# Fused tokenizer, decay mixer and top-2 MoE: the 23 chunks routed in five groups in place of four

**Profile.** The page is one execution under the profiler, slowest core; times in us unless marked ns, Lnnn a source line. Parts: engine busy times, 40 slices in busy tenths (PEclk is TensorE's granted clock), DMA queues, the critical chain, the costliest instruction groups (busy, mean ns, idle before and its releaser), DMA issues. The chain is left out here.

```text
span 755.0 us, 12584 instructions
## 1 busy us (share of the span) xinstructions
PE 539.1 (71%) x3196; PEld 484.7 (64%) x3196; DVE 461.1 (61%) x1935; ACT 234.6 (31%) x644; POOL 451.9 (60%) x485
## 2 busy tenths in 40 slices
PE   2694567673887887679996898779996975989200
PEld 2683456672777686568885887668886864978100
DVE  4676787567465666846875556846645671676322
ACT  2511322202344333333443342324332331434000
POOL 6512376615477773446776666436777775777674
PEclk9797557665698876779997787879989897999655
DMA  7298100110866642196785665178887875999221
GB/s 146 50 305 237 33 26 24 35 29 26 297 206 205 189 145 71 42 312 196 238 260 154 202 203 167 49 241 284 277 264 235 256 233 187 374 343 322 91 80 63
DMA packets 91613, 133.97 MB, mean 177 GB/s; under 512 B 15538, under 2 KB 62890, under 8 KB 91542
## 3 DMA queue, kind: packets, MB, share of 16 engines
q1 hardware_dynamic: 79542, 110.41, 47.2%
q0 software_dynamic: 11520, 22.35, 9.4%
q10 hardware_dynamic: 480, 0.41, 0.4%
HBM read 97.02 MB, written 39.76 MB: 181 GB/s over the span
## 5 line engine op out<-in xcount | busy, mean ns | idle before, releaser
L1107 POOL DMA_INDIRECT xbuf<-x,pos x180 | 184.9, 1027 | 108.7 <-DVE pos L1429 52.8
L671 PE MATMUL gu<-space 128*128 128x256 f32 (+1 forms) x1032 | 233.9, 368 | 10.5 <-DVE space L1610 10.5
L1121 POOL DMA_INDIRECT gat<-ybuf,ypos x180 | 178.7, 993 | 63.4 <-issue 54.5
L1610 DVE SCALAR_TENSOR_TENSOR space<-gu,space 128x256 f32<-128x256 f32 (+1 forms) x258 | 106.6, 418 | 167.3 <-ACT space L999 95.6
L999 ACT ACTIVATE space<-gu,space 128x256 f32<-128x256 f32 (+1 forms) x258 | 109.6, 426 | 284.0 <-PE gu L671 280.0
L671 PEld LDWEIGHTS gu<-space 128*128 128x128 f32 x1032 | 178.0, 215 | 28.5 <-DVE space L1610 12.7
L671 PE MATMUL dn<-space 128*128 128x128 f32 x796 | 127.1, 303 | 23.4 <-DVE space L1610 23.2
L671 PEld LDWEIGHTS dn<-space 128*128 128x128 f32 x796 | 118.6, 216 | 33.8 <-DVE space L1610 29.5
L1055 POOL TENSOR_TENSOR rs<-ve,nhalf 128x4 f32<-128x4 f32 (+2 forms) x39 | 40.6, 1041 | 48.7 <-DVE ve L1344 45.3
L843 PE MATMUL xTp<-cst,space 128*128 128x128 f32 x199 | 48.8, 306 | 24.2 <-DMA space<-xbuf 20.6
L671 PE MATMUL mx<-mixT,yT 128*128 128x128 f32 x128 | 33.7, 422 | 26.1 <-DVE rank L1418 15.5
(11 more groups left out here) (205 smaller groups left out, 696.9 us busy)
## 6 DMA issues: line engine op xcount, KB each, us to landing
space<-wall SPq DMA_DIRECT2D x129, 450.0 KB, 4.8
space<-xbuf SPq DMA_DIRECT2D x70, 128.0 KB
ybuf<-space SPq DMA_DIRECT2D x70, 128.0 KB
xt<-in_txt_dram SPq DMA_DIRECT2D x16, 256.0 KB, 4.9
xbuf<-zero_rows SPq DMA_DIRECT2D x4, 1024.0 KB, 11.3
out_dram<-gat SPq DMA_DIRECT2D x16, 256.0 KB
space<-xbuf SPq DMA_DIRECT2D x59, 64.0 KB
ybuf<-space SPq DMA_DIRECT2D x59, 64.0 KB
```

The costliest lines, as they stand in the source:

```text
L671: return nc.tensor.matmul(o, l, r, start=a, stop=z_)
L1107: nc.gpsimd.indirect_dma_start(out=xbuf, out_offset=bass.IndirectOffsetOnAxis(pos[0:p, c:c + 1], 0), in_=x2[n % NX2][0:p, m // 2 * D:(m // ...
L1121: nc.gpsimd.indirect_dma_start(out=gat[b][0:p, (k * W4 + j) * D:(k * W4 + j + 1) * D], out_offset=None, in_=ybuf[g], in_offset=bass.Indire ...
L1610: V.scalar_tensor_tensor(hid[q % 4][:, 0:cols(k)], gu_ps[q % 3][:, SLOT:SLOT + cols(k)], wts[k % NW][:, W_B + HT + t:W_B + HT + t + 1], si ...
```

**Old kernel.**

| | before |
|---|---|
| time, median of 3 runs | 759.77 us (757.37 to 762.56) |
| the profiled execution | 756.8 us, span 755.0 us |
| TensorE (PE) busy | 539.1 us, 71% |
| VectorE (DVE) busy | 461.1 us, 61% |
| GpSimd (POOL) busy | 451.9 us, 60% |
| ScalarE (ACT) busy | 234.6 us, 31% |
| granted clock of TensorE, mean | 0.8 |

**Computes.**

```python
h = tok_ref(x, gamma, beta, W, b)                  # (16, 169, 128)
h = jnp.concatenate([h, txt], axis=1)              # (16, 681, 128)
h = h + attn_ref(_layernorm(h), log_decay, mix_w, mix_b)
...
    y = p_t[None] * jnp.cumsum(p_s[None] * x, axis=1)
    return y @ mix_w.T + mix_b
...
h = h + ffn_ref(_layernorm(h), Wg, Wgu, bgu, Wd, bd)
...
    topw, topi = jax.lax.top_k(xf @ Wg, 2)
    topw = jax.nn.softmax(topw, axis=-1)
    comb = comb.at[jnp.arange(N)[:, None], topi].add(topw)
    gu = jnp.einsum('nd,edh->enh', xf, Wgu) + bgu[:, None, :]   # (8, N, 512)
    g, u = jnp.split(gu, 2, axis=-1)
    h = jax.nn.silu(g) * u
    eo = jnp.einsum('enh,ehd->end', h, Wd) + bd[:, None, :]
    out = jnp.einsum('end,ne->nd', eo, comb)
```

**Patch.** Only the list of groups is different. Everything that is worked out from it follows: the number of tokens, units and tiles of each group, the slots in which tiles and gathers stand, the sizes of `xbuf`, `ybuf` and the tables. By the formulas of the kernel:

| group of chunks | tokens | units of 128 rows | tiles of 256 + 128 rows | slots for the tiles |
|---|---|---|---|---|
| before 0-3 | 1760 | 35 | 10 + 15 | 128 |
| before 4-11 | 3504 | 62 | 24 + 14 | 112 |
| before 12-18 | 3584 | 63 | 24 + 15 | 64 |
| before 19-22 | 2048 | 39 | 12 + 15 | 39 |
| after 0-3 | 1760 | 35 | 10 + 15 | 80 |
| after 4-8 | 2368 | 44 | 15 + 14 | 80 |
| after 9-13 | 2160 | 41 | 13 + 15 | 80 |
| after 14-18 | 2560 | 47 | 16 + 15 | 64 |
| after 19-22 | 2048 | 39 | 12 + 15 | 39 |

The sums are 199 units in 129 tiles before, 206 units in 140 tiles after.

```diff
@@ -64,7 +64,7 @@
 SLOT = 256
 SUB = SLOT // P
 SHIFT = 7
-GROUPS = [(0, 4), (4, 12), (12, 19), (19, 23)]
+GROUPS = [(0, 4), (4, 9), (9, 14), (14, 19), (19, 23)]
```

**After the run.** Slower: a run takes 0.99% more time than it did.

| | before | after |
|---|---|---|
| time, median (lowest to highest) | 761.16 us (757.37 to 763.09), 4 runs | 768.31 us (766.88 to 769.45), 4 runs |
| ratio to before, 95% interval | | 1.0099 (1.0052 to 1.0146) |
| the profiled execution | 756.8 us, span 755.0 us | 766.9 us, span 765.1 us |
| expert units, tiles | 199, 129 | 206, 140 |

The account below looks back on a forecast made before the run. TensorE was taken to bound every stage with tiles, not tightly, with GpSimd close behind in the third. Terms: 760 + 30 - 26 - 2 + 4 = 766, less 2 us for early idle time, gives 764 us, range 749 to 779.

Parts of the forecast that it names:

- three near-equal outcomes: Whole kernel: chances 0.29 faster by over 1%, 0.34 within 1%, 0.37 slower by over 1%.
- The balance of early and late: Early 15 iterations grow by 30 us, the new turn adds 4 us; the third stage loses 26 us.
- the last stage: Last group's stage: same 39 units of TensorE work, gathers fall from 56 to 40; it may lose 2 us.
- the tail: End of the kernel: the tail of 32 gathers stays.
- The price of a turn: At the added turn of a group: a hole of about 4 us, from the waits for the first tile's rows.
- The price of a unit: Early 15 iterations: 120 units in place of 97, each at 1.3 us, so 23 x 1.3 = 30 us more.
- The prediction's own way to the other side: Early stages, TensorE idle 28 of 133 us at a low clock: extra units cost 0.7 us each, time 750 us.
- The slope between stages: Time per added unit: 1.9 us between the first two stages, judged too steep, and 1.3 us between the next, taken early.
- The gathers moved early: Early 15 iterations: their growth of 30 us was counted from units alone, with no term for gathers.
- The late gain: Third stage: 16 units and 24 gathers go, TensorE and GpSimd fall together, minus 16 x 1.6 = 26 us.

**Why the time came out inside the range, and which steps were wrong.**

The forecast was 764 us (749 to 779), with slower by over 1% as the likeliest of three near-equal outcomes. Measured were 768.3 us, 0.99% over the kernel before, which is just inside the second likeliest, within 1%. The number is right in part by luck: one term was too large, one too small and one missing, as told below, and these errors cancelled.

**Main cause.** A turn from one group of chunks to the next makes VectorE work out the tables of the tiles and the places of the results: 39 small operations of 9.1 us in sum, in the middle of the steps that norm, route and place the next chunks. The change has one more turn. That work alone, put into the kernel of before, made it 1.0113 times as long (1.0034 to 1.0193; 8.6 us by the ratio, 5.4 us by the medians), and 7 us of that stood at the place where it was put in. The same work alone, left out of the changed kernel, brought that to 1.0022 of before (0.9983 to 1.0061). The whole change is 1.0099. The rest of the change nets to about nothing. One thing is not shown: the trace without the tables puts only 2.4 us of its 6.6 us shorter span at the turn itself, since there TensorE's matmuls (17.4 us of 20.3) then fill the iteration.

**The balance of early and late.** The prediction moved 16 units (of 128 rows of expert work each) and 24 gathers out of the last stage but one for 26 us, and paid 32 us for it early, with 7 added units and the turn in that sum. The traces show 24 us late and 35 us early. Both sums held to 3 us, and so did the last stage (2 us forecast, 3 us found) and the tail, taken as unchanged (2.5 us longer).

**The price of a turn: wrong.** It was put at 4 us, read from TensorE's waits for the first tile's rows. That hole is real and free: a drain and refill of the tiles put alone into the kernel before made TensorE wait for 6 us and gave a ratio of 0.9956 (0.9911 to 1.0001), since the next iteration caught up. What costs is the table work of VectorE, which the prediction did not name: the interval between two chunks grew from 15.4 to 21.0 us when it alone was added. Over the whole kernel the term was 5 to 9 us, and it sat on another engine.

**The price of a unit: wrong for the added ones and too high for the moved ones.** The 7 extra units were counted at 1.3 us each, 9 us. Seven units added alone to the first group cost 2 us (ratio 1.0028, 0.9983 to 1.0073), and with seven taken out of the changed kernel the median fell by 2.6 us only, still 1.013 (1.008 to 1.018) of before. The prediction's own way to the other side, that early idle time takes units in, was true of these. The 16 moved units were counted at 1.3 us each too, 21 us; in a kernel with four groups that end at chunks 4, 14, 19 and 23, which moves the same 16 units without a turn or a gather more in the early part, that part took 7 us more than before (316.6 against 309.6), 0.4 us each. The slope between stages that gave 1.3 us had the gathers and whatever else differs between the stages in it too.

**The gathers moved early: a term put at nothing.** The number of gathers is the same before and after, 180. The prediction credited the 24 and 16 that leave the last two stages and left out that these 40 go into the early part, which has 72 in place of 32. Against the kernel that moves 16 units alone, the changed kernel's early part takes 28 us more, for 7 units, one turn and these 40 gathers. With 2 us for the units and 2 to 7 for the turn, an estimate for the gathers is 19 to 24 us, about what the overpriced units had been given. No run moved the gathers alone.

**The late gain: right size, half the reason.** It was read as both engines falling together. In the kernel with groups that end at 4, 14, 19 and 23, which has the same 47 units in this stage but 76 gathers in place of 36, the three iterations between chunks 19 and 22 took 114.3 us against 84.0, while TensorE ran the same matmuls. The kernel before, with 63 units and 60 gathers, took 101.7 us. GpSimd's operations in these stretches are 57, 70 and 80, and each further one cost 1.3 to 1.4 us, although the kernel with 80 had 80 matmuls fewer than the one with 70. So the number of operations on GpSimd, most of them indirect DMAs, goes with the length of that stage in all three, and the units do not: with the gathers left as they were, 16 fewer units would have gained little. Whether the units have a share with 36 gathers, where TensorE was busy for 70.8 us of the 84.0 and GpSimd for 54.4, no run took apart. (The prediction counted 64 gathers in that stage where there are 60 before and 36 after; the difference of 24 it used is right.)

**What stays open.** The split of the early 35 us is by subtraction and not by a run: 7 us for the moved units, 2 us for the added ones, and 26 us for the turn and the 40 gathers together. The iteration behind each turn is long too (26.8 us behind the new one, 14.7 before), and without the tables it still took 27.2 us; no run took that apart.

On the small operations the Trainium skill, in "VectorE: DVE Perf Modes", section "The TRN2 errata — SBUF-src ops pay a fixed extra latency per instruction", says that each operation pays a fixed cost whatever its size, and that only large tiles dilute it; its formula for adding two f32 tensors, (N + 151) cycles at 0.96 GHz, which it measured at 512 and 2048 elements, gives as an estimate 0.17 us at 8 elements, 0.28 at 120 and 0.82 at 640. The trace agrees: 128x8 operations took 0.17 us, a 1x8 took 0.15, a 1x120 took 0.27 and the 128x640 ones 0.82.

**What to carry to other kernels.**

Before cutting work into more groups, list what every group pays once, on every engine, and look for the engine that is fullest in that stretch; a hole on the engine that is busiest over the span may be free while 39 tiny operations on another are not. When work moves from one stage to another, follow every engine's share of it to where it goes: here the gathers that left the late stages came back early. Price a term by adding it alone to the kernel before: a slope between stages mixes everything that differs between them. In a balance of large terms (35 us against 24 here), a small fixed term can decide the sign.

**What the runs showed that was not expected.**

- Seven more tiles of 128 rows, with 7 x 450 KB of weights to load, cost about 2 us (ratio 1.0028) in a stage where TensorE had been busy for 105 of 133 us.
- Six microseconds of forced waiting of TensorE in the middle of a group were made up within the next chunk's iteration (20.8 us in place of 27.1).
- Taking 6.5 us of work from VectorE shortened its iteration by 2.2 us only: TensorE became the full engine, and the same four matmuls took 2.05 us in place of 1.11, at the lower of the two clocks (1.2 in place of 2.4 GHz; granted clock 0.50 and 1.00), with a mean granted clock of 0.83 against 0.92 over the iteration. The Trainium skill, in "TensorE: Matmul & The Clock Gate", section "Part 1: The HAM clock gate (the "warmup" mystery)", says that the clock follows how busy the array has been. The two rows show its two levels; TensorE had idled for about as long ahead of both, so they do not show why one stretch got the lower.
